# Output projections taken slice by slice as their inputs come, and a self-attention by halves of its queries' columns

**Profiler page.** One profiled execution on the slowest core, in us unless ns is written; L12 is line 12 of the kernel. 1 busy time (PEld: TensorE's weight loads), 2 busy tenths in 40 slices (PEclk: granted clock), 3 DMA queues, 4 the chain that ended last, 5 costly groups with the idle time before them and its releaser, 6 DMA issues.

```text
span 288.9 us, 5594 instructions; the slowest of 8 cores (286.7 to 288.9 us)
## 1 busy us (share of the span) xinstructions
PE 258.6 (90%) x2292; PEld 206.6 (72%) x2292; DVE 168.3 (58%) x348; ACT 121.5 (42%) x206; POOL 61.1 (21%) x55
## 2 busy tenths in 40 slices
PE   7699989999899998979989888798898898998994
PEld 7596778889888645755556777698888676775551
DVE  2697899877631367651116489897853063376332
ACT  2173445556896466360313236255465222071110
POOL 0005818846152100000520001142510020000000
PEclk9989999999999999999999999999999999999999
DMA  5992689998053992138069400299950299100000
GB/s 124 333 315 58 164 233 263 259 281 253 2 191 142 290 330 113 19 127 292 1 210 287 186 2 1 94 292 318 323 214 3 101 274 336 53 2 0 2 0 9
DMA packets 8937, 46.94 MB, mean 163 GB/s; under 512 B 1488, under 2 KB 1744, under 8 KB 5840
## 3 DMA queue, kind: packets, MB, share of 16 engines
q1 hardware_dynamic: 8912, 46.59, 52.0%
HBM read 42.32 MB, written 0.07 MB: 147 GB/s over the span
## 4 chain that ended last, share of the span: by engine, by line
PE 65%; DVE 22%; issue 6%; ACT 3%; DMA 2%; SPq 0%; DVEq 0%; ACTq 0%
PE psA L1054 5%; PE psE L1541 3%; PE psE L83 3%; PE psF L74 3%; PE psF L76 3%; PE psF L75 3%; DMA raw<-in_ctx 2%; PE psF L114 2%; PE psE L92 2%; PE psA L74 2%; DVE workspace L1153 2%; DVE workspace L1127 2%; PE psA L1272 2%; PE psA L1527 2%; PE psA L76 2%
## 5 line engine op out<-in xcount | busy, mean ns | idle before, releaser
L264 POOL TENSOR_TENSOR pl<-workspace,ph 128x1152 fp32r<-128x1152 f32 x5 | 13.3, 2661 | 51.1 <-ACT ph L258 51.1
L74 PE MATMUL psE<-ctx_hi,ph 128*128 128x258 f32 x68 | 20.0, 294 | 2.8 <-DVE pl L264 2.8
L74 PE MATMUL psF<-ctx_hi,ph 128*128 128x258 f32 x68 | 20.2, 297 | 0.0
L76 PE MATMUL psF<-ctx_hi,pl 128*128 128x258 f32 x68 | 19.2, 283 | 0.0
L75 PE MATMUL psF<-ctx_lo,ph 128*128 128x258 f32 x68 | 19.2, 283 | 0.0
L76 PE MATMUL psE<-ctx_hi,pl 128*128 128x258 f32 x68 | 19.2, 283 | 0.0
L75 PE MATMUL psE<-ctx_lo,ph 128*128 128x258 f32 x68 | 19.2, 282 | 0.0
L74 PEld LDWEIGHTS psE<-ctx_hi,ph 128*128 128x128 f32 x68 | 12.9, 189 | 3.3 <-DVE pl L264 3.2
L114 PE MATMUL psE<-ident 128*128 128x128 f32 x80 | 13.6, 348 | 1.5 <-POOL ident L386 1.5
L114 PEld LDWEIGHTS psA<-ident 128*128 128x128 f32 x118 | 13.7, 192 | 1.6 <-issue 1.5
L114 PE MATMUL psA<-ident 128*128 128x128 f32 x118 | 14.8, 279 | 0.0
(11 more groups left out here) (440 smaller groups left out, 661.1 us busy)
## 6 DMA issues: line engine op xcount, KB each, us to landing
workspace<-workspace SPq DMA_DIRECT2D x32, 128.0 KB, 4.5
turned_e<-in_e SPq DMA_DIRECT2D x3, 768.0 KB, 9.4
probs_e<-in_e SPq DMA_DIRECT2D x3, 768.0 KB, 8.4
rows_e<-in_e SPq DMA_DIRECT2D x3, 768.0 KB, 15.2
slot_b<-in_f_w SPq DMA_DIRECT2D x2, 1024.0 KB, 7.8
probs_h<-in_f_h SPq DMA_DIRECT2D x2, 1024.0 KB, 8.2
rows_h<-in_f_h SPq DMA_DIRECT2D x2, 1024.0 KB, 13.4
weights_e<-in_e SPq DMA_DIRECT2D x2, 768.0 KB, 13.6
```

Source lines behind the costliest of these rows:

```text
L74: pe.matmul(out, lh, rh, start=start, stop=False)
L76: return pe.matmul(out, ll, rh, start=False, stop=stop)
L264: engine.tensor_tensor(w.pl[e % 2][:, 0:w.tiles, :], pr, w.ph[e % 2][:, 0:w.tiles, :].bitcast(F32), ALU.subtract).then_inc(w.rested, 1)
```

**Timings so far.**

| | us |
|---|---|
| time, median of 3 runs | 295.01 (290.41 to 296.3) |
| time of the profiled execution | 290.65 |
| span of its slowest core (core 3) | 288.9 |
| spans of all cores | 286.7 to 288.9 |

**Computes.**

```python
x = x + cross_attention_0(norm(x), ctx)    # 16 heads of 64, 1024 context rows
x = x + self_attention_0(norm(x))          # differential attention, group norm, Wc
x = x + feed_forward_0(norm(x))            # 256 -> 1024 -> 1024 -> 1024 -> 256
x = x + cross_attention_1(ctx, norm(x))    # 16 heads of 64, 1024 + 64 keys, norm of the output
x = x + self_attention_1(norm(x))          # 8 heads of 128, one shared key and value head
x = x + experts_1(norm(x))                 # 32 routed experts, 8 chosen, and a shared one

# the end of both cross-attentions
out = einsum('bhns,bhsd->bhnd', attn, v).transpose(0, 2, 1, 3).reshape(b, n, 1024)
out = out @ Wo                             # 64 x 1024 by 1024 x 256

# self_attention_1
q = (x @ Wq + bq).reshape(B, T, 8, 128)    # 64 x 1024
k, v = split(x @ Wkv + bkv)                # 64 x 128 each
scores = einsum('bhqd,bkd->bhqk', q + pe, k + pe) / sqrt(128)
probs = softmax(where(causal, scores, lowest))
out = einsum('bhqk,bkd->bhqd', probs, v).reshape(B, T, 1024) @ Wo
```

**Change tried.** Both cross-attentions start the output projection early: six of the eight pairs' slices are multiplied ahead of the last pair's turn, the seventh behind that turn, and the eighth alone after the last copy. In the first, the `keep_clock` of 2 ahead of that turn goes and the 5 behind it become 3; in the second, 3 are added ahead of the last slice. The first self-attention's and the feed-forward network's output projections wait for their input in two parts. The second self-attention does projection, bias, turn, copy, probabilities' turn and copy, sum, copy and output projection by halves of 256 columns, each half in a PSUM bank of its own; the keys' turn comes ahead of the queries' bias, the addition to the values no longer stands ahead of it, and its `keep_clock` matmuls go from 20 + 3 + 4 + 13 + 4 + 4 to 20 + 2 + 13 + 2 + 2.

```diff
-def over_slices(pe, to, xT, w, slices):
+def over_slices(pe, to, xT, w, slices, some=None):
 
-    for t in range(slices):
+    for t in range(slices) if some is None else some:
         h = t % 2
         last = pe.matmul(to[N * h:N * h + N, 0:D], xT[:, t, :], w[:, t, :], start=(t < 2), stop=(t >= slices - 2))
     return last
...
# cross0_tensor
     weigh_values(pe, k, w, wv, PAIRS - 2, 1, k.psD)
-    keep_clock(pe, k, k.psB, 2)
+    k.stream.wait(pe, "wo0")
+    wo = k.stream.at("wo0", PAIRS)
+    pe.wait_ge(w.valued_copied, PAIRS - 2)
+    over_slices(pe, k.psE, k.headT, wo, PAIRS, range(PAIRS - 2))
     weigh_turn(pe, k, w, PAIRS - 1, 1)
-    keep_clock(pe, k, k.psB, 5)
+    pe.wait_ge(w.valued_copied, PAIRS - 1)
+    over_slices(pe, k.psE, k.headT, wo, PAIRS, range(PAIRS - 2, PAIRS - 1))
+    keep_clock(pe, k, k.psB, 3)
     weigh_values(pe, k, w, wv, PAIRS - 1, 1, k.psD)
     keep_clock(pe, k, k.psB, 2)
     pe.wait_ge(w.valued_copied, PAIRS)
-    k.stream.wait(pe, "wo0")
-    over_slices(pe, k.psE, k.headT, k.stream.at("wo0", PAIRS), PAIRS).then_inc(c.fold.done, 1)
+    over_slices(pe, k.psE, k.headT, wo, PAIRS, range(PAIRS - 1, PAIRS)).then_inc(c.fold.done, 1)
...
# attn0_tensor; attn0_vector now counts gnormed once for each of the A0_C parts
-    pe.wait_ge(t.gnormed, 1)
-    over_slices(pe, k.psE, t.yn, wc, A0_C).then_inc(t.fold.done, 1)
+    for c in range(0, A0_C, 2):
+        pe.wait_ge(t.gnormed, c + 2)
+        last = over_slices(pe, k.psE, t.yn, wc, A0_C, range(c, c + 2))
+    last.then_inc(t.fold.done, 1)
...
# ffn0_tensor
-    pe.wait_ge(t.hT_copied, 6)
-    over_slices(pe, k.psE, t.hT[0], k.stream.at("f0_w3", F0_SLICES), F0_SLICES).then_inc(t.fold.done, 1)
+    for g in range(2):
+        pe.wait_ge(t.hT_copied, 5 + g)
+        last = over_slices(pe, k.psE, t.hT[0], k.stream.at("f0_w3", F0_SLICES), F0_SLICES, range(BLOCKS * g, BLOCKS * g + BLOCKS))
+    last.then_inc(t.fold.done, 1)
...
# cross1_tensor
     weigh_values(pe, k, w, wv, PAIRS - 2, 1, k.psD)
+    k.stream.wait(pe, "wo1")
+    wo = k.stream.at("wo1", PAIRS)
+    over_slices(pe, k.psA, k.headT, wo, PAIRS, range(PAIRS - 2))
     weigh_turn(pe, k, w, PAIRS - 1, 1)
+    pe.wait_ge(w.valued_copied, w.before + PAIRS - 1)
+    over_slices(pe, k.psA, k.headT, wo, PAIRS, range(PAIRS - 2, PAIRS - 1))
     weigh_values(pe, k, w, wv, PAIRS - 1, 1, k.psD)
+    keep_clock(pe, k, k.psB, 3)
     pe.wait_ge(w.valued_copied, w.before + PAIRS)
-    k.stream.wait(pe, "wo1")
-    over_slices(pe, k.psA, k.headT, k.stream.at("wo1", PAIRS), PAIRS).then_inc(c.done, 1)
+    over_slices(pe, k.psA, k.headT, wo, PAIRS, range(PAIRS - 1, PAIRS)).then_inc(c.done, 1)
...
# attn1_vector
-    v.wait_ge(t.projected, 1)
-    v.tensor_tensor(t.q, k.psE[:, :], t.qbias, ALU.add).then_inc(t.taken, 1)
+    for g in range(2):
+        cols = slice(g * A1_Q, (g + 1) * A1_Q)
+        v.wait_ge(t.projected, g + 1)
+        v.tensor_tensor(t.q[:, cols], t.halves[g], t.qbias[:, cols], ALU.add).then_inc(t.taken, 1)
     v.tensor_tensor(t.value, k.psF[0:N, A1_HD:2 * A1_HD], t.bkv[0:N, A1_HD:2 * A1_HD], ALU.add).then_inc(t.value_taken, 1)
-    v.wait_ge(t.turned, 1)
-    v.tensor_copy(t.qT, k.psD[:, :].rearrange("p (c q) -> p c q", c=BLOCKS)).then_inc(t.turned_copied, 1)
+    for g in range(2):
+        v.wait_ge(t.turned, g + 1)
+        v.tensor_copy(t.qT[:, 2 * g:2 * g + 2, :], t.turns[g].rearrange("p (c q) -> p c q", c=2)).then_inc(t.turned_copied, 1)
...
-    v.wait_ge(t.pT_done, 1)
-    v.tensor_copy(t.pT, k.psC[0:N, :]).then_inc(t.pT_copied, 1)
-    v.wait_ge(t.summed, 1)
-    v.tensor_copy(t.oT, k.psA[:, 0:HALF].rearrange("p (t n) -> p t n", n=N)).then_inc(t.summed_copied, 1)
+    for g in range(2):
+        v.wait_ge(t.pT_done, g + 1)
+        v.tensor_copy(t.pT[:, g * A1_Q:(g + 1) * A1_Q], t.turns[g][0:N, :]).then_inc(t.pT_copied, 1)
+    for g in range(2):
+        v.wait_ge(t.summed, g + 1)
+        v.tensor_copy(t.oT[:, BLOCKS * g:BLOCKS * g + BLOCKS, :], t.sums[g].rearrange("p (t n) -> p t n", n=N)).then_inc(
+            t.summed_copied, 1)
...
# attn1_tensor
-    both_halves(pe, k.psE, k.yT, k.stream.at("a1_wq", KD), HALF).then_inc(t.projected, 1)
+    wq = k.stream.at("a1_wq", KD)
+    for g in range(2):
+        for d in range(KD):
+            for h in range(2):
+                at = h * HALF + g * A1_Q
+                last = pe.matmul(t.halves[g][N * h:N * h + N, :], k.yT[:, d, :], wq[:, d, at:at + A1_Q], start=(d == 0),
+                                 stop=(d == KD - 1))
+        last.then_inc(t.projected, 1)
     pe.wait_ge(t.keyed, 1)
-    pe.wait_ge(t.value_taken, 1)
-    pe.transpose(k.psF[:, HALF // 2:HALF // 2 + N], t.key, k.ident[0:N, 0:N]).then_inc(t.k_turned, 1)
-    keep_clock(pe, k, idle, 3)
-    pe.wait_ge(t.taken, 1)
-    turn_blocks(pe, k, k.psD[:, :].rearrange("p (c q) -> p c q", c=BLOCKS), t.q).then_inc(t.turned, 1)
-    keep_clock(pe, k, idle, 4)
+    pe.transpose(k.psA[:, 0:N], t.key, k.ident[0:N, 0:N]).then_inc(t.k_turned, 1)
+    for g in range(2):
+        pe.wait_ge(t.taken, g + 1)
+        for c in range(2):
+            last = pe.transpose(t.turns[g][:, c * P:(c + 1) * P], t.q[:, (2 * g + c) * P:(2 * g + c + 1) * P], k.ident[:, :])
+        last.then_inc(t.turned, 1)
+    keep_clock(pe, k, idle, 2)
     pe.wait_ge(t.k_copied, 1)
-    pe.wait_ge(t.turned_copied, 1)
     for c in range(BLOCKS):
+        pe.wait_ge(t.turned_copied, c // 2 + 1)
         last = pe.matmul(k.psB[:, c * N:(c + 1) * N], t.qT[:, c, :], t.kT, start=True, stop=True)
     last.then_inc(t.scored, 1)
     keep_clock(pe, k, idle, 13)
     pe.wait_ge(t.probs, 1)
-    for c in range(BLOCKS):
-        last = pe.transpose(k.psC[0:N, c * P:(c + 1) * P], t.sm[:, c, :], k.ident[:, :])
-    last.then_inc(t.pT_done, 1)
-    keep_clock(pe, k, idle, 4)
-    pe.wait_ge(t.pT_copied, 1)
-    pe.matmul(k.psA[:, 0:HALF], t.value, t.pT, start=True, stop=True).then_inc(t.summed, 1)
-    keep_clock(pe, k, idle, 4)
-    pe.wait_ge(t.summed_copied, 1)
+    for g in range(2):
+        for c in range(2):
+            last = pe.transpose(t.turns[g][0:N, c * P:(c + 1) * P], t.sm[:, 2 * g + c, :], k.ident[:, :])
+        last.then_inc(t.pT_done, 1)
+    keep_clock(pe, k, idle, 2)
+    pe.wait_ge(t.value_taken, 1)
+    for g in range(2):
+        pe.wait_ge(t.pT_copied, g + 1)
+        pe.matmul(t.sums[g], t.value, t.pT[:, g * A1_Q:(g + 1) * A1_Q], start=True, stop=True).then_inc(t.summed, 1)
+    keep_clock(pe, k, idle, 2)
     k.stream.wait(pe, "a1_wo")
-    over_slices(pe, k.psE, t.oT, k.stream.at("a1_wo", A1_HN), A1_HN).then_inc(t.fold.done, 1)
+    for g in range(2):
+        pe.wait_ge(t.summed_copied, g + 1)
+        last = over_slices(pe, k.psE, t.oT, k.stream.at("a1_wo", A1_HN), A1_HN, range(BLOCKS * g, BLOCKS * g + BLOCKS))
+    last.then_inc(t.fold.done, 1)
...
# allocate; A1_Q is 256, each half in a bank of its own
+    t.halves, t.turns = (k.psE[:, 0:A1_Q], k.psB[:, HALF:HALF + A1_Q]), (k.psD[:, 0:A1_Q], k.psC[:, 0:A1_Q])
+    t.sums = (k.psA[:, 0:A1_Q], k.psF[:, 0:A1_Q])
```

More of the change, by code:

```diff
@@ L873, in attn0_vector @@
     for c in range(A0_C):
-        last = v.tensor_scalar(t.yn[:, c, :], values[:, c, :], t.gr[:, c:c + 1], t.gshift[:, c:c + 1], ALU.mult, ALU.add)
-    last.then_inc(t.gnormed, 1)
+        v.tensor_scalar(t.yn[:, c, :], values[:, c, :], t.gr[:, c:c + 1], t.gshift[:, c:c + 1], ALU.mult,
+                        ALU.add).then_inc(t.gnormed, 1)
     fold_vector(v, chain, k, t.fold, k.psE)
@@ L1329, in cross1_tensor @@
     weigh_values(pe, k, w, wv, PAIRS - 2, 1, k.psD)
+    k.stream.wait(pe, "wo1")
+    wo = k.stream.at("wo1", PAIRS)
+    over_slices(pe, k.psA, k.headT, wo, PAIRS, range(PAIRS - 2))
     weigh_turn(pe, k, w, PAIRS - 1, 1)
+    pe.wait_ge(w.valued_copied, w.before + PAIRS - 1)
+    over_slices(pe, k.psA, k.headT, wo, PAIRS, range(PAIRS - 2, PAIRS - 1))
     weigh_values(pe, k, w, wv, PAIRS - 1, 1, k.psD)
+    keep_clock(pe, k, k.psB, 3)
     pe.wait_ge(w.valued_copied, w.before + PAIRS)
-    k.stream.wait(pe, "wo1")
-    over_slices(pe, k.psA, k.headT, k.stream.at("wo1", PAIRS), PAIRS).then_inc(c.done, 1)
+    over_slices(pe, k.psA, k.headT, wo, PAIRS, range(PAIRS - 1, PAIRS)).then_inc(c.done, 1)
 A1_HN, A1_HD = 8, P
+A1_Q = HALF // 2
 def attn1_pool(pool, k):
@@ L1382, in attn1_scalar @@
     a.wait_ge(t.k_turned, 1)
-    a.activation(t.kT, k.psF[:, HALF // 2:HALF // 2 + N], ACT.Copy).then_inc(t.k_copied, 1)
+    a.activation(t.kT, k.psA[:, 0:N], ACT.Copy).then_inc(t.k_copied, 1)
     a.wait_ge(t.shifted, 1)
```

**Effect.** Change in run time: -1.3%.

| | before | after |
|---|---|---|
| time, median of 10 runs, us | 291.02 (from 290.41) | 287.18 (from 286.87) |
| ratio | | 0.9874, 95% interval 0.9855 to 0.9893 |
| time of the profiled execution, us | 290.65 | 288.38 |
| span of its slowest core, us | 288.9 | 286.6 |
| spans of all cores, us | 286.7 to 288.9 | 282.9 to 286.6 |

What follows compares the result with a forecast made beforehand. The prediction took a chain of small steps handing over between TensorE, VectorE and ScalarE as the bound; its terms summed to -4.6 us of 290.65 us, giving 286.0 us, 8 times in 10 between 283.3 and 290.0 us.

Steps and rivals of the forecast that it cites:

- The main cause: Second self-attention: halves, moved keys' turn and fewer clock-keeping matmuls give -2.3 us up to the scores, -1.0 us after the softmax.
- One detail of the forecast: Second self-attention: the first half's addition and turn run under the second half's projection, within the -2.3 us up to the scores.
- Feed-forward network: Feed-forward network's end: half of the last projection fits under the 0.44 us copy and its hand-overs, -0.6 us.
- First self-attention: First self-attention: TensorE is on keys until its projection starts, so the change gives 0.
- First cross-attention: First cross-attention's end: the push delays ScalarE's two context copies, but its lift starts where it did: 0.
- Second cross-attention: Second cross-attention's end: projection's 1.97 us shrink to a 0.25 us slice, early slices push about 1.0 us: -0.7 us.
- The rival: Second self-attention: fewer clock-keeping matmuls drop TensorE's clock, roughly 7 us of matmuls double, time near 293 us; no separate chance.
- The experts behind it: Experts after the second self-attention: they hold their weights already and should simply start earlier; no gain of their own counted.

**Why the prediction was right, and which of its terms were wrong.**

The forecast was 286.0 us, from a sum of -4.6 us; measured were 287.18 us and, stage by stage, -3.55 us. The time lies in its range, and the direction and the main cause hold. The terms of the two cross-attentions failed: forecast 0 and -0.7 us, measured +1.25 and -0.16. A gain of 0.78 us that no term held made up for part of that, so that the sum is off by only 1.05 us is partly luck.

*The main cause.* The kernel is faster mainly by its second self-attention, worth 3.20 of the 3.55 us. Taken by halves, with its keys' turn moved and fewer clock-keeping matmuls, it was to give 3.3 us: 2.3 up to the scores and 1.0 behind the softmax. It gave 3.20: 2.24 ahead of the scores, 0.89 behind the softmax and 0.07 between; its stretch went from 19.34 to 16.14 us. With this part alone in the old kernel the stretch measured 16.15 us and the kernel took 0.9884 of its time. The gain has two parts. With the new order and the fewer clock-keeping matmuls but whole rows of 512 columns the stretch was 17.95 us, so 1.39 us come from what no longer stands ahead of the queries' turn or of the next step. The other 1.80 us come from the halves: one half's addition or copy runs under the other half's matmuls, and only half a step, 0.42 instead of 0.69 us, is left behind the last of them. One detail of the forecast was wrong: it had the first half's turn under the second half's projection, but both are TensorE's work, and the turn began only behind both projections (239.22 us), under the second half's addition.

*Feed-forward network.* Forecast -0.6 us, because half of the last projection fits under the copy of the other half's input; measured -0.66 us, with the projection beginning 0.37 instead of 1.04 us behind the last turn.

*First self-attention.* The forecast left it at nothing, since TensorE is on keys until its projection starts. For its own projection that holds: from the start of its product with the values to the start of the projection it is 4.92 us before (114.70 to 119.62) and 4.93 after (114.93 to 119.86). Its stretch nevertheless fell by 0.78 us. Before, the normalised `x` was ready at 96.35 us, but TensorE was still on keys and turned it only at 97.19, 8.78 us behind the first cross-attention's last reciprocal. That wait was slack, and a later `x` used it up: after, `x` was ready at 97.35 us and turned at 97.40, 9.26 us behind the reciprocal. With the ends of both cross-attentions put back the stretch was 27.02 us again, 0.01 from its old 27.03.

*First cross-attention: the step that failed most.* The forecast said that ScalarE's lift of the upper half of the result would start where it started, so 0. Its end became 1.25 us longer, 0.47 us net of the slack just told. Three things add up to it. The six early slices stand ahead of the last pair's turn and put it 1.06 us later (1.79 instead of 0.73 us behind the reciprocal); the forecast had put this push at about 1.0. ScalarE, however, had only 0.77 us of idle time before its lift in the trace of before, so already a push of 1.0 could not leave the lift in its place. Then the seventh slice and the three clock-keeping matmuls run until 91.64 us, 0.42 us beyond ScalarE's copy, which ends at 91.22: the pair's values start 1.38 us late (3.50 instead of 2.12 us behind the reciprocal), and this the forecast left out. Together they put the lift 0.60 us later. Last, the forecast took VectorE's addition behind the lift to be as long as ever: it fell under GpSimd's subtraction and took 1.11 us instead of 0.42. 0.56 us of later start and 0.69 us of length make the 1.25.

*Second cross-attention: a term mis-sized.* Forecast -0.7, measured -0.16 us. The push was sized about right (1.06 us at the turn, 1.15 at the last slice). What was wrong was the price of the slice left at the end: 0.25 us was one eighth of 1.97, but from its start to the lift the single slice took 0.68 us, where the whole projection had taken 2.00. So 1.32 us were saved, not 1.7, and 1.32 - 1.15 is 0.17. The traces show why an eighth was too little. `over_slices` writes its slices to the two halves of the partitions in turn, and two slices side by side took 0.65 us as one alone does; four took 1.08, six 1.52 and eight 1.95. So each further two cost 0.43 us, the first two 0.65, and one slice as much as two.

When the slices were spread over the gaps (in the second, two ahead of the turn, two behind it, three behind the values and one at the end) and the clock-keeping matmuls between them left out, this end took 6.92 us instead of 7.84, and 8.00 in the old kernel: here the early slices are worth 1.08 us, and their place ahead of the turn had given most of it away. The first cross-attention's end took 6.40 us instead of 7.50. That is still 0.15 more than the old 6.25, as the addition was again 1.11 us long; with the first self-attention behind it, whose stretch was then 26.27 us, the two took 32.67 us instead of the old 33.28.

*The rival.* The strongest way to the other side was that fewer clock-keeping matmuls let TensorE's clock fall in the second self-attention. It did not fall. The profile by stretches of core 3, first before and then after (us, busy time and instructions of PE, PEld, DVE, ACT and POOL, granted clock, DMA share, GB/s), has the clock at 1.00, its 2.4 GHz level, in both; the window after also holds some 2 us of the experts:

```profile
235.00:252.00 17.00, 15.23 (x109) 11.55 (x109) 6.52 (x17) 2.13 (x4) 0.00 (x0) 1.00 0.66 221
```

```profile
235.00:252.00 17.00, 16.26 (x124) 12.81 (x123) 8.87 (x26) 4.75 (x7) 0.00 (x0) 1.00 0.64 211
```

The experts behind it simply started earlier, as forecast: 32.73 us before and after.

**What to carry to other kernels.**

Where small steps hand over between engines, cutting one step in two halves lets the hand-over of one half run under the other (1.80 us here), and it is worth nearly as much to look what stands ahead of the next step without being needed there (1.39 us). Work taken off the end of a chain has to be put where the engine idles: in the second cross-attention six slices ahead of the last pair's turn gave back 1.15 of the 1.32 us that they saved, and the same slices spread over three gaps made its end 0.92 us shorter. What is left alone at the end costs its own latency and not its share of a row (0.68 us here, not 0.25). A step that starts later may fall under another engine's work and be held up by it (1.11 us here, not 0.42), and a later start may also be taken up by slack further on (0.78 us of 1.25 here).

**What the runs showed of the hardware that was not expected.**

VectorE's addition of two SBUF operands (64 x 256, the last step of the first cross-attention) took 0.42 us before, but 1.11 us after, when GpSimd's subtraction of 1.27 us had started 0.43 us ahead of it; it ended 0.42 us after a point 0.15 us before the recorded end of GpSimd's instruction (95.64 - 0.42 against 95.37), as if it had waited and then run at its usual speed. The addition ahead of it, which reads one operand from PSUM, took 0.41 us in the trace of before although it lay wholly under the same subtraction (93.79 to 94.20, under 93.03 to 94.30). With the early slices spread over the gaps the pair met again, and again it was 1.11 us. The trace of before had already held such a case, which the forecast passed over:

```profile
87.78 1.27 POOL L733 TENSOR_TENSOR ctxT_lo<-turned,ctxT_hi 128x512 fp32r<-128x512 f32 x1 [4.45 <-ACT ctxT_hi L702]
...
88.50 0.83 DVE L502 TENSOR_TENSOR x<-x,rows 64x256 f32<-64x256 f32 x1
```

This addition has the same size, and `x` and `rows` are both in SBUF; it took 0.83 us and ended 0.28 us behind GpSimd's subtraction (89.33 against 89.05), as the later one did (0.27 us, 95.64 against 95.37).

The Trainium skill, "SBUF — State Buffer", section "SBUF: two separate sides", says that VectorE and GpSimd share one pair of SBUF ports as an exclusive lock, held for the whole instruction, and that a VectorE instruction with two SBUF inputs needs it against a GpSimd one that reads SBUF. The 1.11 and the 0.41 us of these traces agree.
